# Moving the routing of batch 6 into the expert steps, three copies to ScalarE, and router products to side banks

### What is the reference?

```python
x = x + cross_attention(layernorm(x), ctx)    # 8 batches, 256 rows, D = 256, 16 heads of 64
h = layernorm(x)
logits = einsum('blh,he->ble', h, Wr) + br    # 4 experts
top_expert = argmax(logits, axis=-1)
mask = one_hot(top_expert, 4)
for e in range(4):                            # F = 1024
    h1 = relu(einsum('blh,hf->blf', h, We1[e]) + be1[e])
    out = out + mask[..., e:e+1] * (einsum('blf,fh->blh', h1, We2[e]) + be2[e])
x = x + out
```

### Which lines change?

Batch 6's choice moves to the end of VectorE's list in FFN step 0, its rank product, places and counts to step 1, its send to step 2, and the padding writes that need the counts follow the fifth row load. In the last batch ScalarE copies two v blocks and the transposed router rows. Most out products of the last batch, and the transposes of the first two tiles, run inside the last attention step. The router's transposes, its logits and the ranks leave the ring for score banks 2 and 3 ("side banks"), between one step's exponentials and the next step's scores. Cut to its core:

```diff
+        STEP_OF = {"rk0": 0, "tf": 2, "lg": 3}
+        SIDE = [(b, name) for b in range(B) for name in ("rk0", "tf", "lg") if b >= (2 if name == "rk0" else 1)]
+        def side(b, name):
+            return s_ps[2 if name == "rk0" else 3], side_done, side_free, SIDE.index((b, name))
+        def ring(b, name):
+            jb = job(b, name)
+            return bank_of(jb), m_done, m_free, jb
+        def sides_before_scores(n):
+            b, gq = divmod(n - 1, 4)
+            return sum((c, STEP_OF[name]) <= (b, gq) for c, name in SIDE)
+        def xt_bank(n):
+            return xt_first_ps[n] if n < 2 else xt_ps[n % 2]
...
 SyncE
-            sp.wait_ge(run_done, 1)
-            for e in range(E):
-                row = sp.value_load(run_i[0:1, e:e + 1], min_val=0, max_val=ROWS - PAD)
-                pad(bass.ds(row, PAD), PAD)
             for n in range(NG - 2):
                 sp.wait_ge(xfg_done, n + 1)
                 sp.wait_ge(idx_done, n + 1)
                 load_rows(n + 2, n % 2)
+                if n == 2:
+                    sp.wait_ge(run_done, 1)
+                    for e in range(E):
+                        row = sp.value_load(run_i[0:1, e:e + 1], min_val=0, max_val=ROWS - PAD)
+                        pad(bass.ds(row, PAD), PAD)
...
 GpSimd
-                if gq == 3 and last:
+                if gq == 0 and last:
                     add_b_out(b)
+                if n == 2:
+                    send(B - 2)
-            send(B - 2)
...
 ScalarE
+            def v_evacuate_act(jb, hf, kt):
+                act.wait_ge(m_free, jb)
+                act.wait_ge(m_done, jb + 1)
+                c = (hf * TB + kt) * CH
+                a.activation(v_sb[:, c:c + CH], bank_of(jb), ACT.Copy).then_inc(m_free, 1)
+            def xf_evacuate_act(site, split):
+                bank, done, freed, c = site
+                act.wait_ge(xt_done, split)
+                act.wait_ge(freed, c)
+                act.wait_ge(done, c + 1)
+                a.activation(xt_f[:, :], bank[:, :], ACT.Copy).then_inc(freed, 1)
+                if last and gq == 2:
+                    v_evacuate_act(job(b, "v1a"), 1, 0)
+                if last and gq == 2:
+                    v_evacuate_act(job(b, "v1b"), 1, 1)
+                    xf_evacuate_act(side(b, "tf"), B)
-            w2_high(0, 4)
-            out_high(NQ - 1)
             xg_evacuate(0, 0)
             xg_evacuate(1, 1)
-            w2_high(4, 12)
+            out_high(NQ - 1)
+            w2_high(0, 12)
...
 VectorE
-            W1_EARLY = {0: (), 1: (), 2: (6, 7), 3: (10,)}
+            W1_EARLY = {0: (), 1: (), 2: (6,), 3: ()}
-                if gq == 2:
+                if gq == 2 and not last:
                     v_evacuate(job(b, "v1a"), 1, 0)
+                if gq == 2 and last:
+                    w1_low(7)
-                    v_evacuate(job(b, "v1b"), 1, 1)
+                        v_evacuate(job(b, "v1b"), 1, 1)
                     if not first:
-                        xf_evacuate(job(b, "tf"), B if last else b + 2)
+                        if not last:
+                            xf_evacuate(side(b, "tf"), b + 2)
                 if gq == 3 and last:
-                    w1_low(11)
+                    w1_low(10, 11)
-                        logits(job(b, "lg"))
-                        choose(job(b, "lg"))
+                        logits(side(b, "lg"))
+                        if not last:
+                            choose(side(b, "lg"))
...
             w1_low(12)
-            dve.wait_ge(rk6_done, 1)
-            link(v.tensor_copy(rkc[:, :], rk6_ps[:, 0:2 * TB * E]))
-            places(B - 2)
-            v.tensor_copy(run_i[:, :], run[:, :]).then_inc(run_done, 1)
+            xg_low(0, 0)
+            xg_low(1, 1)
             w1_low(13)
             out_low(NQ - 1)
-            xg_low(0, 0)
-            xg_low(1, 1)
             w1_low(14, 15)
...
                 if n == 0:
                     w2_low(10, FCH)
+                    choose(side(B - 1, "lg"))
                 if n == 1:
+                    dve.wait_ge(rk6_done, 1)
+                    v.tensor_copy(rkc[:, :], rk6_ps[:, 0:2 * TB * E]).then_inc(rk6_free, 1)
+                    dve.wait_ge(rk6_free, 1)
+                    places(B - 2)
+                    v.tensor_copy(run_i[:, :], run[:, :]).then_inc(run_done, 1)
                     ffn_norm_b(B - 1)
...
 TensorE, scores
+                if k == 1 and n > 0:
+                    wait(pe, side_free, sides_before_scores(n))
 TensorE, attention steps
+            def project_out_part(t, a, z):
+                pe.wait_ge(m_free, job(B, f"out{t}") - 1)
+                return project_out_pairs(job(B, f"out{t}"), t, 1, a, z)
                 if gq == 0 and b >= 2:
-                    pe.wait_ge(m_free, job(b, "rk0") - 1)
-                    rank(b - 2, bank_of(job(b, "rk0"))).then_inc(m_done, 1)
+                    pe.wait_ge(exp_done, 4 * n + 3)
+                    rank(b - 2, side(b, "rk0")[0]).then_inc(side_done, 1)
-                if gq == 3 and last:
-                    router(b)
+                if not more:
+                    project_out_part(0, 0, HP - 4)
+                    project_out_part(1, 0, HP - 4)
                 transpose_p(n, 0)
                 transpose_p(n, 1)
...
-                        transposes(job(b, "tf"), xf[:, :])
+                        pe.wait_ge(exp_done, 4 * n + 4)
+                        transposes_into(side(b, "tf")[0], xf[:, :]).then_inc(side_done, 1)
-                    if not first:
-                        router(b)
+                if gq == 3 and not first:
+                    pe.wait_ge(exp_done, 4 * n + 4)
+                    pe.wait_ge(side_free, side(b, "tf")[3] + 1)
+                    router(side(b, "lg"))
...
-                    pe.wait_ge(m_free, job(B, "out0"))
-                    project_out_pairs(job(B, "out0"), 0, 1, 0, HP - 4)
-                    rank(B - 2, rk6_ps).then_inc(rk6_done, 1)
+                    pe.wait_ge(ol_done, n)
+                    project_out_part(0, HP - 4, HP - 2)
+                    project_out_part(1, HP - 4, HP - 2)
+                    x_in_tile(0, 0)
+                    pe.wait_ge(side_free, side(b, "lg")[3] + 1)
+                    x_in_tile(1, 1)
 TensorE, between attention and FFN
-            x_in_tile(0, 0)
-            x_in_tile(1, 1)
-            project_out_pairs(job(B, "out0"), 0, 1, HP - 4, HP - 2)
-            project_out_pairs(job(B, "out1"), 1, 1, 0, HP - 2)
 TensorE, FFN steps
+                if n == 1:
+                    pe.wait_ge(ysb_done, 1)
+                    rank(B - 2, rk6_ps).then_inc(rk6_done, 1)
+                if n == 2:
+                    pe.wait_ge(rk6_free, 1)
```

More of the change, by code:

```diff
@@ L179, in attention_and_routed_ffn @@
         xt_ps = banks[6:8]
-        rk6_ps = banks[2]
+        rk6_ps = banks[4]
+        xt_first_ps = banks[2:4]
         x_in, x_rest_in, wq_in, wk_in, wv_in, wo_in, consts_in, gate_in, b1_in = (
@@ L200, in attention_and_routed_ffn @@
         m_done, m_free = sem("m_done"), sem("m_free")
-        rk6_done = sem("rk6_done")
+        side_done, side_free = sem("side_done"), sem("side_free")
+        rk6_done, rk6_free = sem("rk6_done"), sem("rk6_free")
         var_done, rstd_done, xn_done = sem("var_done"), sem("rstd_done"), sem("xn_done")
@@ L243, in attention_and_routed_ffn @@
         FIRST = ("qa0", "qb0", "pc", "qa1", "qb1", "px", "qa2", "v1a", "qb2", "v1b", "qa3", "v0a", "qb3", "v0b")
[L244 to L248, removed]
+        SECOND = ("qa0", "out0", "qb0", "pc", "qa1", "out1", "qb1", "px", "qa2", "v1a", "qb2", "v1b",
+                  "qa3", "v0a", "qb3", "v0b")
+        JOBS = ("qa0", "out0", "qb0", "pc", "qa1", "out1", "qb1", "px", "qa2", "v1a", "qb2", "v1b",
+                "qa3", "v0a", "qb3", "v0b")
+        LAST = ("qa0", "out0", "qb0", "qa1", "out1", "qb1", "qa2", "v1a", "qb2", "v1b")
         AFTER = ("out0", "out1", "tf", "lg", "rk")
@@ L260, in bank_of @@
         def bank_of(jb):
-            last = {job(B, "out0"): banks[1][:, :], job(B, "out1"): banks[3][:, :],
-                    job(B, "tf"): banks[5][:, :], job(B, "lg"): banks[5][:, :], job(B, "rk"): banks[4][:, :]}
+            last = {job(B, "tf"): banks[5][:, :], job(B, "lg"): banks[5][:, :], job(B, "rk"): banks[4][:, :]}
             return last[jb] if jb in last else m_ps[jb % 2][:, :]
+        STEP_OF = {"rk0": 0, "tf": 2, "lg": 3}
[10 more added lines that the diff above has]
+            return xt_first_ps[n] if n < 2 else xt_ps[n % 2]
         def weight_slot(c):
@@ L317, in attention_and_routed_ffn @@
         W1_POOL = {1: (0, 1, 2), 2: (3, 4), 3: (8,)}
+        W2_POOL = ()
         def plan_of(n):
@@ L745, in _ @@
             quads(body)
-            w2_high(0, 4)
-            out_high(NQ - 1)
             def xg_evacuate(n, par):
                 act.wait_ge(xgt_ps_done, n + 1)
-                a.activation(xgt_hi[:, par * DC * P:(par + 1) * DC * P], xt_ps[par][:, 0:DC * P],
```

(68 more changed lines are left out.)

### What did one profiled run look like?

The page is one execution under the profiler, slowest core; times in us unless marked ns, Lnnn a source line. Parts: engine busy times, 40 slices in busy tenths (PEclk is TensorE's granted clock), DMA queues, the critical chain, the costliest instruction groups (busy, mean ns, idle before and its releaser), DMA issues.

```text
span 558.8 us, 11714 instructions
## 1 busy us (share of the span) xinstructions
PE 521.3 (93%) x4202; PEld 454.7 (81%) x4202; DVE 369.3 (66%) x887; ACT 304.1 (54%) x865; POOL 220.2 (39%) x266
## 2 busy tenths in 40 slices
PE   3899999999999999999999999988785989999995
PEld 2778898889889889889888988876665989999994
DVE  3887657666765875675687477689785675555552
ACT  4777766676756667755676665676750111112220
POOL 1254443254453355435344534555421332223331
PEclk9999999999999999999999999999797999999998
DMA  7600062000000000000000000313750111111100
GB/s 269 229 22 1 2 233 88 1 21 1 2 20 20 2 20 21 1 1 21 20 2 20 1 2 12 115 66 114 272 154 0 39 59 39 40 40 39 32 26 11
DMA packets 20614, 29.00 MB, mean 52 GB/s; under 512 B 2383, under 2 KB 17104, under 8 KB 20432
## 3 DMA queue, kind: packets, MB, share of 16 engines
q1 hardware_dynamic: 17792, 19.86, 11.4%
q0 software_dynamic: 1680, 4.22, 2.0%
q10 hardware_dynamic: 1088, 4.19, 2.0%
HBM read 22.06 MB, written 6.60 MB: 51 GB/s over the span
## 4 chain that ended last, share of the span: by engine, by line
PE 83%; DVE 9%; ACT 3%; issue 1%; DMA 1%; POOL 1%; DVEq 0%; POOLq 0%; SPq 0%
PE bank L1234 18%; PE bank L1235 16%; PE bank L1236 16%; PE bank L1300 9%; PE bank L1287 9%; PE bank L1273 8%; PE bank L1444 3%; PE bank L1261 2%; ACT p_sb L647 2%; DVE w_lo L1039 2%; PE bank L1323 1%; DMA w_lo<-in_w_kv 1%; DVE w_lo L1031 1%; DVE t_f L927 1%; POOL p_sb L541 1%
## 5 line engine op out<-in xcount | busy, mean ns | idle before, releaser
L541 POOL TENSOR_TENSOR p_sb<-p_sb,inv_sum 128x512 f32<-128x512 f32 x128 | 132.4, 1048 | 160.9 <-DVE inv_sum L869 160.9
L647 ACT ACTIVATE p_sb<-bank,neg_max 128x256 f32<-128x256 f32 x256 | 118.8, 478 | 36.7 <-DVE neg_max L863 36.7
L655 ACT ACTIVATE pt_sb<-bank 128x512 f32<-128x512 f32 x128 | 70.4, 605 | 61.6 <-PE bank L1287 61.6
L863 DVE TENSOR_REDUCE neg_max<-bank 128x2 f32<-128x512 f32 x128 | 81.3, 679 | 10.0 <-PE bank L1273 9.9
L762 ACT ACTIVATE h1t_hi<-bank 128x512 fp32r<-128x512 f32 x38 | 20.7, 595 | 112.4 <-PE bank L1444 112.4
L858 DVE TENSOR_TENSOR qk_lo_sb<-bank,qk_hi_sb 128x512 fp32r<-128x512 f32 x64 | 44.1, 688 | 54.1 <-ACT qk_hi_sb L642 54.1
L1287 PE MATMUL bank<-ident,p_sb 128*128 128x128 f32 x512 | 69.4, 279 | 7.9 <-DVE o_lo L876 5.3
L1287 PEld LDWEIGHTS bank<-ident,p_sb 128*128 128x128 f32 x512 | 59.7, 145 | 12.3 <-POOL p_sb L541 10.1
L1300 PE MATMUL bank<-pt_sb,v_sb 128*64 128x256 f32 x512 | 62.3, 385 | 0.0
L600 POOL DMA_INDIRECT out_x<-y_sb,idx x19 | 19.1, 1004 | 94.0 <-DVE y_sb L1150 94.0
L647 ACT ACTIVATION_READ_ACCUMULATOR p_sb<-bank,neg_max 128x1 f32 x256 | 54.0, 211 | 0.0
(11 more groups left out here) (173 smaller groups left out, 1373.4 us busy)
## 6 DMA issues: line engine op xcount, KB each, us to landing
w_lo<-in_we ACTq DMA_DIRECT2D x4, 1024.0 KB, 9.1
w_lo<-in_we SPq DMA_DIRECT2D x4, 1024.0 KB, 9.8
xg<-expert_rows SPq DMA_DIRECT2D x19, 129.5 KB, 2.1
c_in<-in_ctx SPq DMA_DIRECT2D x8, 256.0 KB, 2.7
expert_rows<-xn SPq DMA_DIRECT2D x5, 388.5 KB
x_all<-in_x SPq DMA_DIRECT2D x1, 1792.0 KB, 10.4
w_lo<-in_w_kv SPq DMA_DIRECT2D x3, 512.0 KB, 6.9
x_all<-in_be SPq DMA_DIRECT2D x1, 1536.0 KB, 9.2
```

Source lines behind the costliest of these rows:

```text
L541: g.tensor_tensor(pv, pv, rs, ALU.mult).then_inc(norm_done, 1)
L647: last = a.activation(p_sb[:, (h * TB + t) * S:(h * TB + t + 1) * S], s_ps[h][:, t * S:(t + 1) * S], ACT.Exp, bias=neg_max[:, h * TB + t:h ...
L655: a.activation(pt_sb[:, h * TB * S:(h + 1) * TB * S], t_ps[h % 2][:, :], ACT.Copy).then_inc(pt_done, 1)
L863: v.tensor_reduce(neg_max[:, h * TB:(h + 1) * TB], s_ps[h][:, :].rearrange("p (t k) -> p t k", t=TB), AX.X, ALU.max, negate=True).then_inc ...
```

### What were the times without the change?

| | before |
|---|---|
| median of 3 runs | 560.52 us (559.85 to 561.74) |
| the profiled execution | 560.77 us, span 558.8 us |
| TensorE busy | 521.3 us (93%) |
| VectorE busy | 369.3 us (66%) |
| ScalarE busy | 304.1 us (54%) |
| GpSimd busy | 220.2 us (39%) |

### What did the forecast say?

It took VectorE to bound the passage from the last attention steps to the first expert tile: 7.3 us off its list, about 2.8 us taken back, net 4.5 us, so 556.0 us, range 552.3 to 559.8.

### Faster or slower?

Faster: a run takes 0.85% less time than it did.

The changed kernel takes 555.1 us (median of 6 runs, 555.0 to 557.96) against 560.79 us for the kernel before on the same chip; the ratio is 0.9915, with an interval of 0.9892 to 0.9937. The ratios are those of the fast runs with their 95% intervals, and they differ a little from the quotient of the two medians. The profiled execution took 555.05 us, with a span of 553.1 us.

The account below looks back on a forecast made before the run.

Parts of the forecast that it names:

- its largest term: Routing of batch 6 off VectorE's list ahead of the second expert weights: choice 2.4 us, rank and places 2.8 us.
- VectorE's list decides the passage: Last attention steps to first expert tile: VectorE bounds, so taking 7.3 us off its list should move the end.
- a lump of 2.8 us: Taken back from 7.3 us: VectorE reaches the last batch's tail early and waits before the second weights' first low half.
- the step that failed: Batch 6's choice (2.4 us), rank and places (2.8 us) counted as gain when moved behind TensorE's 7.8 us wait.
- the term with the wrong size and place: Moving most out products into the last attention step shortens the tail; VectorE waits there, about 2.8 us taken back.
- The padding I expect to fit: Padding writes move later, ahead of row loads in one queue; expected to fit, with no cost reckoned.
- The way to the other side: Side banks: in about 20 attention steps scores wait for a copy, 0.3 us each, 6 us lost, 562 us; slower 0.09.

### Why the time was right and its largest term wrong

The passage is here the stretch from VectorE's first score maximum in the third step of the last batch to its last low half of the second expert weights: 48.8 us before, 41.7 us after. What follows it to the end are the FFN steps.

**The time.** 556.0 us was predicted and 555.1 us measured. That it came so near was luck: two terms missed in opposite directions. The routing of batch 6 brought far less than reckoned, the out products far more.

**That VectorE's list decides the passage: half right.** The reckoning took 7.3 us of list off VectorE (copies 2.1, choice 2.4, rank and places 2.8) and counted them as path, less a lump of 2.8 us. For the copies this holds: put back on VectorE, they lengthen the passage from 41.7 to 43.7 us, and the time goes from a ratio of 0.9913 to 0.9962 against the kernel before, 2.7 us.

**The routing: the step that failed.** Choice, rank and places were 5.2 us of the 7.3 us. With these put back into the changed kernel, the first split of the second weights starts only 0.7 us later, the passage is 2.4 us longer, and the time is the same as with the whole change (ratios 0.9915 and 0.9913; by their intervals up to about 0.3% could hide). With the copies and the out products put back, so that the routing moved without them, the kernel was 0.3% slower than before. In the last attention step the end is set by TensorE (transposes of P, out products, the last attention product), so VectorE without the routing just waits: 2.0 us in the changed kernel, 4.0 us with the routing moved without the other two.

Much of the 5.2 us was no work either. Of the 2.8 us for rank and places, 1.52 us was a wait of VectorE for the rank product, which the sum counted as list. And part of the 2.4 us of the choice was a wait inside its instructions: its multiplication of 128x8 took 1.20 us beside a GpSimd operation. With the routing put back, where GpSimd adds the output bias three steps earlier, the whole choice took 0.9 us, and rank and places 1.3 us.

**The out products: the term with the wrong size and place.** They were reckoned as a relief behind the last attention product that comes back as a wait. Put back there, they lengthen the passage by 3.8 us, the largest single part. In the changed kernel they run while TensorE would wait for the low half of the attention output (3.1 us before, 1.9 us with the products put back). In the kernel before, TensorE's row with the wait, and a window (us, busy time and count of each engine, then granted clock, DMA share, GB/s):

```profile
395.82 2.97 PE L1287 MATMUL bank<-ident,p_sb 128*128 128x128 f32 x12 [3.11 <-DVE o_lo L876]
```

```profile
395.00:400.00 5.00, 3.85 (x17) 3.17 (x17) 4.59 (x9) 4.49 (x13) 4.30 (x4) 0.51 1.02 361
```

The granted clock from 395 to 400 us was 0.51 before and 0.50 with the products put back, and 1.00 in the changed kernel. The clock is most of the gain: the same 40 products ahead of the last attention product take 4.56 us in the changed kernel and 7.89 us with the out products put back. Those 3.33 us, less 0.99 us by which that stretch starts earlier with the products put back, plus 1.42 us behind it, are the 3.8 us. The prediction had no term for the clock.

**The main cause of the 5.7 us.** TensorE's first product with the second expert weights starts at 418.1 us instead of 425.3 us. The larger part is that the out products now run where TensorE stood, so that its clock stays at the upper level (3.8 us, of which 3.33 us is the clock); the smaller is that ScalarE does the three copies (2.0 us). The move of the routing without these two, with the side banks and the early transposes of two tiles still in, shortened the passage by 1.3 us, and the three add up to the 7.1 us measured. Then 1.4 us of it are given back in the FFN steps.

**"The padding I expect to fit": wrong.** The late padding writes slow a store from 2.4 to 4.4 us, that store's end releases the rows of tile 5, VectorE stands 1.65 us for them and TensorE 1.1 us; the FFN steps take 135.1 us instead of 133.65 us. Issued one row load later, the padding moved the wait one step on and won nothing. With the routing and padding back in their old place the FFN steps took 133.7 us. In all six profiles with late routing and padding they took 135.1 to 137.85 us, so moving the routing cost 1.4 to 4.2 us there, and won 1.3 to 2.4 us in the passage: by itself it brought nothing that these runs can show.

**The side banks: no cost seen.** The way to the other side was 20 attention steps in which scores wait for a copy, 6 us in all. The third step of the last batch begins at 376.3 us after and 376.4 us before (375.0 to 377.7 us among all profiles with side banks), so such a loss did not come. No run put the side banks, or the early transposes of the tiles, back by themselves.

### What carries over to other kernels?

The length of a list that is taken off a busy engine is a gain only up to the next point at which that engine waits for another; before crediting it, follow both engines to the next meeting, here the transposes and the last attention product of TensorE, and take out of the list what was itself a wait. Work that TensorE has to do anyway was worth most in this kernel where TensorE would stand: it saved little of the wait itself but 3.3 us at the lower clock behind it. Bulk writes that are needed only later still delay the small transfers that a chain hangs on; look for a place where no store that releases a load runs beside them.

### What did the runs show of the hardware?

Small VectorE operations can last as long as a neighbour on GpSimd. In the kernel before, a multiplication of 128x8 on VectorE took 1.20 us:

```profile
399.12 1.20 DVE L915 TENSOR_TENSOR score<-eq,e_w 128x8 f32<-128x8 f32 x1
```

GpSimd's timeline of the same kernel there:

```profile
399.03 1.27 POOL L529 TENSOR_TENSOR stage<-x_all,bo_b 128x512 f32<-128x512 f32 x1
```

They end together, at 400.32 and 400.30 us; the same multiplication with GpSimd idle took 0.17 us, at 418.31 us in the changed kernel. The Trainium skill, "SBUF — State Buffer", section "SBUF: two separate sides", states that VectorE (in a two-port mode, or with two SBUF inputs against a GpSimd operation that reads SBUF) and GpSimd share a pair of ports as an exclusive lock, which goes to the one that starts first and is held for the whole instruction. The trace agrees: GpSimd started first, and VectorE took 1.20 against 0.17 us.

After a wait of TensorE the granted clock did not always fall. In the changed kernel 1.4 us at 400 us and 1.1 us in step 3 left it at 1.00; in another profile of that kernel 1.5 us in step 3 was followed by 0.79 over 8 us, and with the out products put back 1.9 us was followed by 0.50 from 395 to 400 us. In these runs a wait of 1 to 2 us had no fixed price. At the lower level the same work took longer by more than any of these waits: the same 40 products took 7.89 us at a mean granted clock of 0.57 and 4.56 us at 1.00.
